# A state-space layer and a low-rank layer on one core: convolution products set one or two at a time among output products

## The chip, the cores and the metric

The kernel runs on one NeuronCore of a Trainium2 chip. The metric is the device time in microseconds of one execution; lower is better. TensorE multiplies matrices (PE in the profile, PEld for its loads of weights), VectorE (DVE), ScalarE (ACT) and GpSimd (POOL) work on elements, SyncE (SP) issues transfers between HBM and the on-chip memory. Each engine runs its own instructions in the order in which they are written, and waits on semaphores for the others.

## The reference

The input x has 32 batches, 64 channels and 1024 times. Two residual layers follow each other. The first is a long convolution along time, one response per channel; the second is a linear layer of 1024 to 1024 with a low-rank part that is chosen by each batch's label.

```python
def _L0_cond_ref(u, log_dt, C, log_A_real, A_imag, D, length):
    K = _get_kernel(log_dt, C, log_A_real, A_imag, Lq)     # [64, 1024]
    ...
    y = jnp.fft.irfft(uf * kf[None], n=n)[..., :Lq]        # causal convolution with K
    y = y + u * D[:, None]
    mask = (jnp.arange(Lq)[None, :] < length[:, None]).astype(u.dtype)
    return y * mask[:, None, :]

def _L1_cond_ref(input, weight, bias, lora_A, lora_B, labeler_index):
    base = jnp.einsum('bsi,oi->bso', input, weight) + bias
    labelers_A = lora_A[labeler_index]
    ax = jnp.einsum('bsi,bir->bsr', input, labelers_A)
    delta = jnp.einsum('bsr,or->bso', ax, lora_B)
    return base + delta * LORA_SCALING

x = x + _L0_cond_ref(x, ...)
x = x + _L1_cond_ref(x, ...)
```

## The kernel before, in words

**Tiling.** The 64 channels ("heads") go in 16 groups of 4. A group has 4 x 32 = 128 rows of x (head, batch), and time is cut into 8 blocks of 128. `step(g, j, pair)` is written for each engine, and `pipeline` calls it for g = 0 to 15 (a hardware loop in the middle). There is no scheduler: the order on each engine is the order in the code.

**The convolution** of a head multiplies Toeplitz blocks of its response (`t_sb`) with the transposed x of the group (`u`). Both are split into a high and a low half, so three products replace one. Per block distance d there are three products of 256 or 224 columns (d = 0 and 1), or a double one (t_h with u's two halves) and a single one (d from 2 to 7, from 384 and 192 columns down to 64 and 32): 18 products per head, which accumulate in the PSUM bank of the head (`p_conv`). `convolve` first waits for `s_ul` (the low half of u, made by GpSimd), `s_tl` (the low half of the head's Toeplitz blocks, made by VectorE) and `s_cm` (the bank is read out).

**The linear layer** multiplies x1, the first layer's result in two halves (`x1_h`, `x1_l`), with the weights (`wt_h`, `wt_l`) into three PSUM banks, `p_out`, part 0 (384 columns, of which 160 are the low-rank layer's first products), part 1 and part 2 (400 each). `second(g, j, part)` runs 8 blocks of 3 products, 24 per part. After part 0, VectorE selects and sums the label's 32 values (`choose_ax`: four instructions), TensorE transposes them (`transpose_ax`), ScalarE copies them, and `update(g, part)` adds the low-rank product and the bias to each part.

**A step of TensorE** before the change: part 0 of group g; convolutions of heads 0 and 1 of group g + 1; `transpose_ax(g)`; convolutions of heads 2 and 3; update of part 0; part 1; update of part 1; transposes of x for group g + 2 (into the banks of heads 0 and 1); `sum_states(g + 3)` for a later response; part 2; update of part 2.

**The other engines in a step.** ScalarE: waves and decays for group g + 3; `copy_low_y(g + 1, 0)` (heads 0 and 1 of the convolution); copy of the transposed ax; `copy_low_y(g + 1, 1)` (heads 2 and 3); result of part 0 (`finish`); `high_x1(g + 1)` in two halves; high Toeplitz blocks of heads 0 and 1 of group g + 2; result of part 1; `evacuate_x(g + 2)`, which writes `u` and `xt`; high blocks of heads 2 and 3; result of part 2. VectorE: `phases(g + 3)`; `choose_ax(g)`; `powers_of_w(g + 3)`; mask, residual and low half of x1 for group g + 1; low Toeplitz blocks of group g + 2; response of group g + 3. GpSimd: two pieces for a later response and `low_u(g + 2)`, which waits for `xt` and sets `s_ul`. There is one buffer of `u`: it is written for group g + 2 only when all four convolutions of group g + 1 are done.

Of the kernel before, what the change touches and what calls it, by code (L numbers as in the profile page):

```python
# [2 lines left out]

# [17 lines left out]
NB = L // P  # L21
# [32 lines left out]
def build(nc, x, length, labeler, log_dt, C, log_A_real, A_imag, D, weight, bias, lora_A, lora_B, out):  # L54
    with ExitStack() as ctx:
# [6 lines left out]
        def sem(name):  # L62
            return ctx.enter_context(nc.semaphore(name))
# [144 lines left out]
        s_conv = sem("s_conv")  # L208
# [7 lines left out]
        s_axp = sem("s_axp")  # L216
# [12 lines left out]
        def wait(eng, s, v):  # L229

            if not (isinstance(v, int) and v <= 0):
                eng.wait_ge(s, v)

        def known(v, lo, hi):

            return not isinstance(v, int) or lo <= v < hi

        def uses(ahead, j, pair):

            return pair + (j + ahead) // 2 + 1  # L240

        def pipeline(eng, step):


            for g in range(2):
                step(g, g % 2, g // 2)
            with eng.Fori(1, 6) as pair:
                for j in range(2):
                    step(2 * pair + j, j, pair)
            for g in range(12, GROUPS):  # L250
                step(g, g % 2, g // 2)
# [541 lines left out]
        @block.tensor  # L793
        def _(pe):
            T = nc.tensor

            def transpose_x(g, j, uses_):
                pe.wait_ge(s_x_in[j], 16 * uses_)
                wait(pe, s_cm, 2 * (g - 1) + 1)
                for k in range(NB):  # L800
                    last = T.transpose(p_x[:, k, :], x_tok[:, j, k * P:(k + 1) * P], ident[:, :])  # L801
                last.then_inc(s_xtr, 1)

            def convolve(g, h):

                pe.wait_ge(s_ul, g + 1)
                pe.wait_ge(s_tl, GH * g + h + 1)
                if h % 2 == 0:
                    wait(pe, s_cm, 2 * (g - 1) + h // 2 + 1)
                both = p_conv[:, h, 2 * B:W_ + LOW].rearrange("p (i c) -> p i c", i=2)  # L810
                for d in range(NB):
                    o, n = p_conv[:, h, d * B:W_], W_ - d * B
                    t_h, t_l = (t_sb[:, h, part, d * P:(d + 1) * P] for part in range(2))
                    u_h, u_l = u[:, h, 0, 0:n], u[:, h, 1, 0:n]
                    if d < 2:
                        T.matmul(o, t_h, u_h, start=(d == 0), stop=False)  # L816
                        T.matmul(o, t_h, u_l, start=False, stop=False)  # L817
                    else:
                        T.matmul(both[:, :, (d - 2) * B:], t_h, u[:, h, :, 0:n], start=False, stop=False,  # L819
                                 skip_group_check=True)  # L820
                    last = T.matmul(o, t_l, u_h, start=False, stop=(d == NB - 1))  # L821
                last.then_inc(s_conv, 1)

            def sum_states(g):
                pe.wait_ge(s_coef, g + 1)
                wait(pe, s_k_copy, g)
                for h in range(GH):
                    last = T.matmul(p_kk[:, h * Q:(h + 1) * Q], coef[:, h, :], fine[:, h, :], start=True, stop=True)  # L828
                last.then_inc(s_ksum, 1)

            def project(j, part, k):
                at, n = PARTS[part]
                o, cols = p_out[:, part, 0:n], slice(at, at + n)
                xh, xl = x1_h[:, j, k, :], x1_l[:, j, k, :]
                T.matmul(o, xh, wt_h[:, k, cols], start=(k == 0), stop=False)  # L835
                T.matmul(o, xh, wt_l[:, k, cols], start=False, stop=False)  # L836
                return T.matmul(o, xl, wt_h[:, k, cols], start=False, stop=(part == 0 and k == NB - 1))  # L837

            def second(g, j, part):
                wait(pe, s_out, 3 * (g - 1) + part + 1)  # L840
                for k in range(NB):
                    if part == 0 and k in (0, NB // 2):
                        pe.wait_ge(s_x1l, 2 * g + 1 + k // (NB // 2))
                    last = project(j, part, k)
                if part == 0:
                    last.then_inc(s_axp, 1)

            def transpose_ax(g):
                pe.wait_ge(s_ax4, g + 1)
                T.transpose(p_ax_t, ax4[:, :, :].rearrange("p a r -> p (a r)"), ident[:, :]).then_inc(s_axtr, 1)  # L850

            def update(g, part):
                pe.wait_ge(s_ax4t, g + 1)
                at, n = PARTS[part]
                skip = AR if part == 0 else 0
                T.matmul(p_out[:, part, skip:n], ax4t[:, :], b4[:, at + skip - AR:at + n - AR],  # L856
                         start=False, stop=True, skip_group_check=(part == 0)).then_inc(s_main, 1)

            def step(g, j, pair):
                second(g, j, 0)  # L860
                if known(g + 1, 0, GROUPS):
                    convolve(g + 1, 0)
                    convolve(g + 1, 1)
                if known(g + 2, 0, GROUPS):
                    pe.wait_ge(s_k_copy, g + 3)
                if not known(g + 1, 0, GROUPS):
                    second(g, j, 1)
                transpose_ax(g)
                if known(g + 1, 0, GROUPS):
                    convolve(g + 1, 2)  # L870
                    convolve(g + 1, 3)
                    update(g, 0)
                    second(g, j, 1)
                    update(g, 1)
                    if known(g + 2, 0, GROUPS):
                        transpose_x(g + 2, j, uses(2, j, pair))
                    if known(g + 3, 0, GROUPS):
                        sum_states(g + 3)
                    second(g, j, 2)
                else:  # L880
                    second(g, j, 2)
                    update(g, 0)
                    update(g, 1)
                update(g, 2)

            def transpose_w(ob):
                pe.wait_ge(s_w_diag[ob], 1)
                for k in range(NB):
                    last = T.transpose(p_w[ob][:, k, :], w_raw[ob][:, k * P:(k + 1) * P], ident[:, :])  # L889
                last.then_inc(s_w_tr[ob], 1)  # L890

            def transpose_par(first, end):
                for i in range(first, end):
                    last = T.transpose(p_par[:, i * H:(i + 1) * H], z[:, i, :], ident[0:H, 0:H])
                last.then_inc(s_par_t, 1)

            pe.wait_ge(s_const, 2)
            transpose_w(0)
            transpose_w(1)
            pe.wait_ge(s_z, 1)  # L900
            transpose_par(0, 3)
            transpose_x(0, 0, 1)
            pe.wait_ge(s_w_mid, 1)
            transpose_w(2)
            pe.wait_ge(s_z, 2)
            transpose_par(3, 5)
            pe.wait_ge(s_w_mid, 2)
            transpose_w(3)
            pe.wait_ge(s_xt, 1)
            transpose_w(4)  # L910
            sum_states(0)
            for ob in range(5, NB):
                pe.wait_ge(s_w_l, ob - 4)
                transpose_w(ob)
            sum_states(1)
            pe.wait_ge(s_w_l, 6)
            convolve(0, 0)
            pe.wait_ge(s_bl, 2)
            for k in range(NB):
                last = T.transpose(in_p_out[:, k, :], b_rep[:, k, :, :].rearrange("p a r -> p (a r)"), ident[:, :])  # L920
            last.then_inc(s_b_tr, 1)
            for h in range(1, GH):
                convolve(0, h)
            pe.wait_ge(s_cm, 1)
            transpose_x(1, 1, 1)
            sum_states(2)
            pe.wait_ge(s_al, 1)
            pe.wait_ge(s_w_l, NB)
            pe.wait_ge(s_b4, 1)
            pipeline(pe, step)  # L930


# [19 lines left out]
```

## Time and profile before

| | |
|---|---|
| median of 3 runs | 460.11 us (458.37 to 462.44) |
| profiled execution, time | 459.41 us |
| profiled execution, span from first to last instruction | 457.6 us |
| TensorE busy | 393.8 us (86% of the span), 2701 products |
| VectorE busy | 311.4 us (68%) |
| ScalarE busy | 217.0 us (47%) |
| GpSimd busy | 95.0 us (21%) |
| mean granted TensorE clock | 0.937 |

The first 82 us prepare the weights, the responses of the first groups and the first convolution; 16 steps follow, up to about 447 us. Records of products overlap, since they are pipelined: their distance from start to start is their cost, not their length. Busy time of the whole run mixes the preparation and the steps, so the steps are read by themselves.

### The profile page before, as it was taken

Reading aid. Unit: us, or ns where it says so; the run is one execution under the profiler, and the core shown is the slowest. Engines: PE = TensorE matmul, PEld = TensorE weight load, DVE = VectorE, ACT = ScalarE, POOL = GpSimd, SP = SyncE. Lnnn points to the kernel's source line nnn. Section 1 sums busy time; section 2 is a strip of 40 time slices with the busy share of each in tenths; the row PEclk is TensorE's granted clock in tenths of the full one; section 3 lists DMA queues with packets and bytes.
Section 4 is the critical chain, followed back from the end, with each engine's and each line's share of the span. In section 5 each row is a group of like instructions: output and inputs, shape, how many; then the busy total and the mean of one; then the engine's idle time right before and its main releaser. Section 6 shows DMA issues by size and latency. Waiting matters only on the chain.

```text
span 457.6 us, 7515 instructions
## 1 busy us (share of the span) xinstructions
PE 393.8 (86%) x2701; PEld 387.4 (85%) x2701; DVE 311.4 (68%) x563; ACT 217.0 (47%) x307; POOL 95.0 (21%) x95
## 2 busy tenths in 40 slices
PE   0363280999999999999999999999999999999990
PEld 0252280999999999999999999999999999999990
DVE  6849679667786867787777777878687767363310
ACT  1276537345446554564547364736473737070201
POOL 2360304204030312222222222222222202020000
PEclk9757595799999999999999999999999999999997
DMA  5957251503526261616161617162616251611011
GB/s 152 224 114 197 86 185 44 179 10 110 169 95 183 70 206 58 219 53 218 57 218 58 210 65 210 67 200 70 205 65 203 68 179 72 174 58 47 1 46 46
DMA packets 25050, 55.95 MB, mean 122 GB/s; under 512 B 11464, under 2 KB 11720, under 8 KB 25032
## 3 DMA queue, kind: packets, MB, share of 16 engines
q1 hardware_dynamic: 24676, 55.69, 39.6%
q8 instruction: 11, 0.18, 0.2%
q10 hardware_dynamic: 356, 0.02, 0.0%
q14 instruction: 7, 0.06, 0.0%
HBM read 47.02 MB, written 8.68 MB: 122 GB/s over the span
## 4 chain that ended last, share of the span: by engine, by line
PE 84%; DMA 6%; ACT 5%; DVE 1%; SPq 1%; issue 1%; ACTq 0%; DVEq 0%
PE p_out L835 16%; PE p_out L836 15%; PE p_out L837 15%; PE p_conv L819 13%; PE p_conv L821 10%; DMA x_tok<-in_x 4%; PE p_conv L816 4%; PE p_conv L801 3%; PE p_conv L817 3%; PE p_out L856 2%; DMA t_raw<-k_rows 2%; PE p_k L828 1%; ACT L417 1%; PE p_conv L889 1%; ACT t_sb L436 1%
## 5 line engine op out<-in xcount | busy, mean ns | idle before, releaser
L835 PE MATMUL p_out<-wt_h,x_h 128*128 128x400 f32 (+1 forms) x384 | 133.7, 348 | 0.0
L836 PE MATMUL p_out<-wt_l,x_h 128*128 128x400 f32 (+1 forms) x384 | 132.2, 344 | 0.0
L837 PE MATMUL p_out<-wt_h,x_l 128*128 128x400 f32 (+1 forms) x384 | 131.7, 343 | 0.0
L821 PE MATMUL p_conv<-u,t_sb 128*128 128x256 f32 (+7 forms) x512 | 121.3, 252 | 0.0
L617 DVE TENSOR_TENSOR t_sb<-t_raw,t_sb 128x1024 fp32r<-128x1024 f32 x64 | 95.3, 1530 | 28.1 <-ACT t_sb L436 28.1
L821 PEld LDWEIGHTS p_conv<-u,t_sb 128*128 128x128 f32 x512 | 98.9, 193 | 0.0
L819 PE MATMUL p_conv<-u,t_sb 128*128 128x384 f32 (+5 forms) x384 | 91.9, 313 | 0.0
L348 POOL TENSOR_TENSOR u<-xt,u 128x1024 fp32r<-128x1024 f32 x16 | 38.4, 2398 | 178.9 <-ACT xt L430 178.9
L819 PEld LDWEIGHTS p_conv<-u,t_sb 128*128 128x128 f32 x384 | 73.7, 192 | 0.0
L835 PEld LDWEIGHTS p_out<-wt_h,x_h 128*128 128x128 f32 x384 | 72.9, 190 | 0.6
L836 PEld LDWEIGHTS p_out<-wt_l,x_h 128*128 128x128 f32 x384 | 72.8, 190 | 0.0
L837 PEld LDWEIGHTS p_out<-wt_h,x_l 128*128 128x128 f32 x384 | 72.7, 189 | 0.0
L436 ACT ACTIVATE t_sb<-t_raw 128x1024 fp32r<-128x1024 f32 x64 | 64.3, 1055 | 2.6 <-DMA t_raw<-k_rows 2.6
L442 ACT ACTIVATE low_y<-p_conv 128x384 f32<-128x384 f32 x32 | 15.6, 486 | 72.3 <-PE p_conv L821 72.3
L816 PE MATMUL p_conv<-u,t_sb 128*128 128x256 f32 (+1 forms) x128 | 39.5, 308 | 0.0
L626 DVE TENSOR_TENSOR low_y<-p_conv,low_y 128x384 f32<-128x384 f32 x32 | 17.8, 556 | 30.9 <-ACT low_y L442 30.8
L817 PE MATMUL p_conv<-u,t_sb 128*128 128x256 f32 (+1 forms) x128 | 35.7, 279 | 0.0
L422 ACT ACT_TABLE_LOAD x15 | 19.2, 1283 | 33.7 <-DVE whole L592 29.4
L828 PEld LDWEIGHTS p_k<-wave,coef 128*32 128x32 f32 x128 | 5.6, 117 | 32.4 <-DVE coef L604 30.0
L448 ACT ACTIVATE x_h<-x 128x512 fp32r<-128x512 f32 x32 | 19.4, 633 | 28.3 <-DVE x L641 28.3
L828 PE MATMUL p_k<-wave,coef 128*32 128x32 f32 x128 | 7.4, 204 | 29.5 <-DVE coef L604 29.5
L598 DVE TENSOR_TENSOR wave<-wave,decay 128x384 f32<-128x384 f32 x16 | 10.0, 627 | 32.8 <-ACT decay L417 26.3
(156 smaller groups left out, 513.0 us busy)
## 6 DMA issues: line engine op xcount, KB each, us to landing
t_raw<-k_rows SPq DMA_DIRECT2D x64, 512.0 KB, 10.4
x_tok<-in_x SPq DMA_DIRECT2D x16, 512.0 KB
out_x<-out_sb SPq DMA_DIRECT2D x15, 512.0 KB
t_raw<-in_L_cond_weight SPq DMA_DIRECT2D x4, 512.0 KB, 13.0
w_in<-in_L_cond_weight SPq DMA_DIRECT2D x2, 512.0 KB, 20.0
a_raw<-in_L_cond_lora_A SPq DMA_DIRECT2D x5, 128.0 KB, 5.3
x_tok<-in_L_cond_weight SPq DMA_DIRECT2D x1, 512.0 KB, 21.0
out_sb<-in_L_cond_weight SPq DMA_DIRECT2D x1, 512.0 KB, 21.4
```

Of the source, the lines that this page charges most:

```text
L348: nc.gpsimd.tensor_tensor(by_head(1), xt[:, j, :, :].rearrange("p k (h b) -> p h k b", h=GH), by_head(0).bitcast(F32), ALU.subtract).then_ ...
L422: nc.scalar.activation(wave[:, :, :], whole[:, :, :], ACT.Sin, scale=TWO_PI).then_inc(s_sin, 1)
L436: nc.scalar.activation(t_sb[:, h, 0, :], t_raw[:, h, ::-1], ACT.Copy).then_inc(s_th, 1)
L448: nc.scalar.activation(x1_h[:, j, half, :], x1[:, half, :], ACT.Copy).then_inc(s_x1h, 1)
L617: V.tensor_tensor(t_sb[:, h, 1, :], t_raw[:, h, ::-1], t_sb[:, h, 0, :].bitcast(F32), ALU.subtract).then_inc(s_tl, 1)
L816: T.matmul(o, t_h, u_h, start=(d == 0), stop=False)
L817: T.matmul(o, t_h, u_l, start=False, stop=False)
L819: T.matmul(both[:, :, (d - 2) * B:], t_h, u[:, h, :, 0:n], start=False, stop=False, skip_group_check=True)
L821: last = T.matmul(o, t_l, u_h, start=False, stop=(d == NB - 1))
L835: T.matmul(o, xh, wt_h[:, k, cols], start=(k == 0), stop=False)
L836: T.matmul(o, xh, wt_l[:, k, cols], start=False, stop=False)
L837: return T.matmul(o, xl, wt_h[:, k, cols], start=False, stop=(part == 0 and k == NB - 1))
```

## The change

The convolution becomes a generator, `head_products`, which gives way after each product. `second` takes such a generator (`beside`) and draws from it behind each of its own products: one product of the convolution after the first, two after the second, one after the third, and one more after each second block. A part has 24 products and two heads have 36, and the draws are 8 x 4 + 4 = 36, so two heads are used up at the end of a part. Part 0 of group g now runs among heads 0 and 1 of group g + 1, part 1 among heads 2 and 3. Both updates, of part 0 and of part 1, come after part 1. The other engines' orders stay as they are; the semaphores and the waits keep their meaning.

```diff
             def convolve(g, h):
+                for _ in head_products(g, h):
+                    pass
+
+            def head_products(g, h):
                 pe.wait_ge(s_ul, g + 1)
                 pe.wait_ge(s_tl, GH * g + h + 1)
...
                     if d < 2:
                         T.matmul(o, t_h, u_h, start=(d == 0), stop=False)
+                        yield
                         T.matmul(o, t_h, u_l, start=False, stop=False)
...
+                    yield
                     last = T.matmul(o, t_l, u_h, start=False, stop=(d == NB - 1))
-                last.then_inc(s_conv, 1)
+                    if d == NB - 1:
+                        last.then_inc(s_conv, 1)
+                    yield
...
-            def project(j, part, k):
+            def project(j, part, k, beside):
...
                 T.matmul(o, xh, wt_h[:, k, cols], start=(k == 0), stop=False)
+                next(beside, None)
                 T.matmul(o, xh, wt_l[:, k, cols], start=False, stop=False)
+                next(beside, None)
+                next(beside, None)
                 return T.matmul(o, xl, wt_h[:, k, cols], start=False, stop=(part == 0 and k == NB - 1))
...
-                    last = project(j, part, k)
-                if part == 0:
-                    last.then_inc(s_axp, 1)
+                    last = project(j, part, k, beside)
+                    if part == 0 and k == NB - 1:
+                        last.then_inc(s_axp, 1)
+                    next(beside, None)
+                    if k % 2 == 1:
+                        next(beside, None)
+                for _ in beside:
+                    pass
...
             def step(g, j, pair):
-                second(g, j, 0)
                 if known(g + 1, 0, GROUPS):
-                    convolve(g + 1, 0)
-                    convolve(g + 1, 1)
+                    second(g, j, 0, chain(head_products(g + 1, 0), head_products(g + 1, 1)))
+                else:
+                    second(g, j, 0)
...
                 transpose_ax(g)
                 if known(g + 1, 0, GROUPS):
-                    convolve(g + 1, 2)
-                    convolve(g + 1, 3)
+                    second(g, j, 1, chain(head_products(g + 1, 2), head_products(g + 1, 3)))
                     update(g, 0)
-                    second(g, j, 1)
                     update(g, 1)
```

In the changed file the lines of part products 835, 836 and 837 are 844, 846 and 849; those of the convolution 816, 817, 819 and 821 are 821, 823, 825 and 828; 801, 828, 850 and 856 are 802, 837, 867 and 873.

TensorE at the start of part 0 of step 1, before the change; behind the last update of the step before come only products of part 0:

```order
L837 MATMUL p_out<-wt_h,x_l 128x400
L856 MATMUL p_out<-b,ax4t 128x400 [waits s_ax4t]
L835 MATMUL p_out<-wt_h,x_h 128x384 [waits s_x1l,s_out]
L836 MATMUL p_out<-wt_l,x_h 128x384
L837 MATMUL p_out<-wt_h,x_l 128x384
```

The same place after the change:

```order
L849 MATMUL p_out<-wt_h,x_l 128x400
L873 MATMUL p_out<-b,ax4t 128x400 [waits s_ax4t]
L844 MATMUL p_out<-wt_h,x_h 128x384 [waits s_x1l,s_out]
L821 MATMUL p_conv<-u,t_sb 128x256 [waits s_cm,s_tl,s_ul]
L846 MATMUL p_out<-wt_l,x_h 128x384
L823 MATMUL p_conv<-u,t_sb 128x256
L828 MATMUL p_conv<-u,t_sb 128x256
```

The convolution's first product, with its three waits, moved from behind part 0's 24 products to behind the first of them.

TensorE around the transpose of ax, before the change:

```order
L821 MATMUL p_conv<-u,t_sb 128x64
L819 MATMUL p_conv<-u,t_sb 128x2x32
L821 MATMUL p_conv<-u,t_sb 128x32
L850 MATMUL p_k<-ident,ax 128x128 [waits s_ax4,s_k_copy]
L816 MATMUL p_conv<-u,t_sb 128x256 [waits s_cm,s_tl,s_ul]
```

The same place after the change (L849 is the last product of part 0):

```order
L828 MATMUL p_conv<-u,t_sb 128x64
L849 MATMUL p_out<-wt_h,x_l 128x384
L825 MATMUL p_conv<-u,t_sb 128x2x32
L828 MATMUL p_conv<-u,t_sb 128x32
L867 MATMUL p_k<-ident,ax 128x128 [waits s_ax4,s_k_copy]
L844 MATMUL p_out<-wt_h,x_h 128x400
L821 MATMUL p_conv<-u,t_sb 128x256 [waits s_cm,s_tl,s_ul]
```

Between part 0's last product and the transpose stood all 36 products of two heads; two of them are left there.

## Rows read from the trace of the kernel before

**Rows 1.** Middle stretch: length; busy PE, PEld, DVE, ACT, POOL; clock; DMA share, GB/s.

```profile
245.60:269.00 23.40, 23.40 (x165) 23.15 (x165) 17.87 (x30) 12.85 (x19) 5.65 (x5) 1.00 0.40 135
```

**Rows 2.** TensorE in order of time, one step: start, length, line, output<-inputs, tile, count.

```profile
236.87 0.35 PE L856 MATMUL p_out<-b,ax4t 128*128 128x224 f32 x1
237.06 0.35 PE L835 MATMUL p_out<-wt_h,x_h 128*128 128x400 f32 x1
...
241.42 0.35 PE L856 MATMUL p_out<-b,ax4t 128*128 128x400 f32 x1
241.60 1.03 PE L801 MATMUL p_conv<-ident,x_tok 128*128 128x128 f32 x8
...
242.94 0.45 PE L835 MATMUL p_out<-wt_h,x_h 128*128 128x400 f32 x1
...
247.44 0.34 PE L856 MATMUL p_out<-b,ax4t 128*128 128x400 f32 x1
247.62 0.34 PE L835 MATMUL p_out<-wt_h,x_h 128*128 128x384 f32 x1
...
251.79 0.28 PE L816 MATMUL p_conv<-u,t_sb 128*128 128x256 f32 x1
...
255.97 0.33 PE L850 MATMUL p_k<-ident,ax 128*128 128x128 f32 x1
...
260.32 0.35 PE L856 MATMUL p_out<-b,ax4t 128*128 128x224 f32 x1
```

**Rows 3.** A product and two weight loads inside a head's convolution, by time.

```profile
252.66 0.25 PE L821 MATMUL p_conv<-u,t_sb 128*128 128x192 f32 x1
252.66 0.19 PEld L819 LDWEIGHTS p_conv<-u,t_sb 128*128 128x128 f32 x1
252.77 0.19 PEld L821 LDWEIGHTS p_conv<-u,t_sb 128*128 128x128 f32 x1
```

**Rows 4.** ScalarE, then GpSimd, by time, after the convolution; in brackets idle time before.

```profile
260.51 0.49 ACT L442 ACTIVATE low_y<-p_conv 128x384 f32<-128x384 f32 x1 [3.55 <-PE p_conv L821]
...
263.07 1.23 ACT L448 ACTIVATE x_h<-x 128x512 fp32r<-128x512 f32 x2 [1.82 <-DVE x L641]
264.21 2.00 ACT L436 ACTIVATE t_sb<-t_raw 128x1024 fp32r<-128x1024 f32 x2
...
266.49 1.02 ACT L427 ACTIVATE u<-p_conv 128x1024 fp32r<-128x1024 f32 x1
267.40 1.02 ACT L430 ACTIVATE xt<-p_conv 128x1024 f32<-128x1024 f32 x1
...
245.31 2.40 POOL L348 TENSOR_TENSOR u<-xt,u 128x1024 fp32r<-128x1024 f32 x1 [9.04 <-ACT xt L430]
...
268.50 2.40 POOL L348 TENSOR_TENSOR u<-xt,u 128x1024 fp32r<-128x1024 f32 x1 [10.29 <-ACT xt L430]
```

**Rows 5.** Around `choose_ax` of step 14 by time; and the phases' end in step 7.

```profile
415.21 0.33 PE L837 MATMUL p_out<-wt_h,x_l 128*128 128x384 f32 x1
415.59 0.33 DVE L651 TENSOR_TENSOR ax_sel<-p_out,half_hot 128x160 f32<-128x160 f32 x1 [1.75 <-PE p_out L837]
...
416.66 0.19 DVE L660 TENSOR_TENSOR ax<-ax 128x32 f32<-128x32 f32 x1
...
252.96 1.06 DVE L592 TENSOR_TENSOR whole<-turns_h,whole 128x384 f32<-128x384 f32 x1
```

**Rows 6.** Stretches around stops of TensorE (columns as in rows 1); one low-clock product.

```profile
38.80:41.20 2.40, 0.00 (x0) 0.00 (x0) 2.30 (x5) 1.02 (x1) 0.00 (x0) 1.00 1.03 256
54.30:58.30 4.00, 3.94 (x23) 3.88 (x24) 3.20 (x9) 0.00 (x0) 0.00 (x0) 0.50 0.12 35
80.90:85.60 4.70, 4.70 (x21) 4.64 (x22) 3.80 (x8) 1.28 (x1) 1.37 (x2) 0.50 0.18 52
446.90:450.80 3.90, 0.00 (x0) 0.00 (x0) 0.00 (x0) 0.78 (x2) 0.00 (x0) 1.00 0.15 22
...
82.79 0.32 PE p_out L835
```

More of the change, by code:

```diff
@@ L2 @@
 from contextlib import ExitStack
+from itertools import chain
 import concourse.bass as bass
@@ L835, in project, with second @@
                 T.matmul(o, xh, wt_h[:, k, cols], start=(k == 0), stop=False)
+                next(beside, None)
                 T.matmul(o, xh, wt_l[:, k, cols], start=False, stop=False)
+                next(beside, None)
+                next(beside, None)
                 return T.matmul(o, xl, wt_h[:, k, cols], start=False, stop=(part == 0 and k == NB - 1))
-            def second(g, j, part):
+            def second(g, j, part, beside=iter(())):
                 wait(pe, s_out, 3 * (g - 1) + part + 1)
```

## The prediction

> **What bounds the kernel now.** I looked first at the table by stretch, then at TensorE's instructions in order of time through one whole step, then at the other engines between the same two moments. In the middle of the run TensorE is busy for every microsecond of a step, at the full granted clock [rows 1]; the waits of the other engines cost nothing, and only TensorE's own order and time matter. A step lasts 23.45 us, from one update of part 0 to the next (236.87 to 260.32), and [rows 2] give its pieces: 0.19 us update, 4.36 us part 1 (237.06 to 241.42), 0.18 us update, 1.34 us transposes of x and state sums, 4.50 us part 2, 0.18 us update, 4.17 us part 0 (247.62 to 251.79), 4.18 us of convolutions of heads 0 and 1, and from 255.97 the small transpose of ax with heads 2 and 3 up to 260.32. There is no gap in it, so a wait that the new order brings is added in full, and it can be paid for only by faster products.
>
> **Are the products faster one among the other?** In the convolution the loads of weights set the pace of short products. At 252.66 a product of 192 columns starts, and in the same moment the load for the product after it; the next load starts at 252.77, 0.11 us later, which is the time of one load where loads stand in a row [rows 3]. So the load of a product starts when the product ahead of it starts, never sooner, and each product costs the longer of its own streaming and the next one's load (0.11 us). Such a sum does not depend on the order: a long product (0.174 us, 4.17 us / 24) ahead of a short one is 0.174 + 0.11 us, in a row or apart. I take 0 for this part. Its bound below: if each load hid behind a long product, a head would cost only its streaming. The 128x400 products stream 400 columns in 0.1817 us (4.36 us / 24), and a head has 3 x (256 + 224 + ... + 32) = 3456 columns, 1.57 us instead of 2.09 (4.18 / 2); that saves 0.52 us x 4 heads x 15 steps = 31 us. Its bound above: 0.01 us for each change from one stream to the other, 72 a step, 11 us; no row shows such a change to cost anything.
>
> The Trainium skill (TensorE: Matmul & The Clock Gate, Part 2, the step on LDWEIGHTS) says that TensorE's queue is a partial reorder window, from which weight loads are pulled ahead of products in flight if they go to the background buffer. If that went several loads deep, the short loads would vanish among the long products, and the sum would be the 31 us less named above; the rows show a depth of one.
>
> **The new wait for low u.** The change puts the first product of head 0 behind the first product of part 0. It needs s_ul, the low half of u for the next group, which GpSimd makes. Let E be the moment when the convolution of the last head ends, which in the rows is the start of the update at 260.32. From E on this chain runs, whatever TensorE does: ScalarE copies low_y at 260.51; VectorE makes x1 from it; ScalarE takes x1_h at 263.07, then the two high blocks of T at 264.21, part 1's result, u at 266.49 and xt at 267.40; GpSimd subtracts from 268.50 for 2.40 us, to 270.90 [rows 4]. That is E + 10.58 us; in the step before it is 247.71 - 236.87 = 10.84 us, the larger end. With 0.02 us for the signal I take E + 10.6. ScalarE's order is not changed, so transposes of x that end sooner move nothing: u stands behind x1_h and the T blocks on its queue.
>
> Today TensorE has 10.75 us until part 0 starts (260.32 + 0.19 + 4.36 + 0.18 + 1.34 + 4.50 + 0.18) and another 4.17 us of part 0 before it asks for low u: the cover is 14.9 us and the wait does not show. After the change part 1 lies ahead of E, and part 0 no longer stands ahead of the question. What is left between E and the first convolution product is 0.19 + 0.18 + 1.34 + 4.50 + 0.18 + 0.17 = 6.56 us. The wait is 10.6 - 6.56 = **4.04 us**. Behind it on TensorE's queue stands all of part 0, so nothing fills it. It occurs where a step's convolution needs a u made in the step before: groups 1 to 14, 14 times (step 0 finds its u from the preamble, step 15 has no convolution). 14 x 4.04 = 56.6 us. The chain goes round (E, low u, products, next E), so no wait is won back later. The bounds are 4.0 and 4.3 us each, 56 to 60 us.
>
> **The wait for ax.** Today 4.18 us of heads 0 and 1 lie between part 0's last product and the transpose of ax, and cover VectorE's selection. Now two short products do. The row where VectorE was idle prices the chain: part 0's last product starts at 415.21 and streams to about 415.39; VectorE selects at 415.59, and its last subtraction ends at 416.66 + 0.19 = 416.85 [rows 5], 1.46 us after the stream. Two products of 0.11 us cover 0.22; 1.24 is idle, and the transpose's weights are ax itself, so their 0.11 us of load stand open too: **1.35 us**, in 15 steps (0 to 14), 20 us. VectorE is free at that time: its phases of the next-but-two group end at 252.96 + 1.06 = 254.02, that is 17.2 us after the E at 236.87, and part 0's last product now ends 10.6 + 8.2 us after it. Update and copy of ax have all of part 1 as cover. The wait for the kernel copy stands before the same transpose and asks for something finished long before, 0. The later low half of x1 has room: it is ready before the high blocks of T that stand behind it, while part 0 starts at E + 6.4.
>
> **The clock.** Through the steps, in which TensorE never stops, the granted clock is at 2.4 GHz. Where it stopped at that level, the clock fell to 1.2 GHz 2.4 us into the stop (38.8 to 41.2) and 3.9 us into the last one (446.9 to 450.8). After it had begun again it stayed low for 4.0 us (54.3 to 58.3) and 4.7 us (80.9 to 85.6), and a 384-column product took 0.32 us [rows 6] instead of 0.174. A stop of 4.04 us is longer than both, so I expect a fall in nearly each. At the low level half the time is lost: 2.0 to 2.35 us. Part of the low stretch can lie inside the stop, so I take the lower end, **2.0 us**, 14 times: 28 us. The ax wait of 1.35 us is shorter than both; I take no fall there.
>
> **Sum.** 56.6 + 20.3 + 28 = 104.9 us on a span of 457.6 us: 562.5 us, and with the 1.8 us that the profiled execution's time (459.41) has beside its span, **564 us**. That execution lies 0.7 us under the median of 460.11, too little to correct for.
>
> **Rivals.**
> (a) The clock holds. Then 28 us go: 536 us. For it: the 3.9 us row shows that nearly 4 us can pass at the high level. Against it: the other stop fell after 2.4 us. 0.17.
> (b) The clock falls at the ax waits too, or stays low longer: 15 x 2.0 = 30 us more, 594 us. For it: two stops in each step instead of none; against it: no row shows a fall in a gap so short. 0.10.
> (c) Loads are hidden one among the other, waits as above: 564 - 31 = 533 us. Against it the starts of loads in [rows 3]. 0.06. This is the Trainium skill's rule at more than a depth of one (page and part as above).
> (d) Not slower: the same hidden loads, 31 us or 2.1 us a step, and waits that stay under this. It decides only if low u and ax together cost below 2.1 us a step, that is, if low u were ready by E + 7.3 us instead of 10.6. With no wait at all it would give 428 us; the order of ScalarE's queue excludes most of it. 0.02.
> Left over is 0.03, for a wait for low u that is shorter since VectorE starts at once on each piece (3 us each, 14 x 1.04 = 15 us less: 549 us).
>
> **How the numbers follow.** My sum's chance is 0.62. The range holds (a) and (c) and goes to within 6 us of (b): 530 to 588 us. Faster by over 1% 0.01, within 1% (about what three runs between 458.37 and 462.44 can tell from nothing) 0.01, slower 0.98.
>
> **What would show it.** TensorE's first convolution product of a step waits about 4 us, released by GpSimd's subtraction; the transpose of ax about 1.3 us, released by VectorE; steps last some 30.8 us (23.45 + 4.04 + 1.35 + 2.0); the clock over the middle lies near 0.91 instead of 1.00 (5 to 6 us of 30.8 at the low level); products' starts, at the full clock, are 0.17 to 0.18 us apart behind long ones, 0.11 behind short ones. It is wrong if the pair of a long and a short product takes less than 0.28 us at the full clock, if the wait for low u is under 3 us, or if the clock stays at 1.00.

## The result and the profile after

The changed kernel takes 564.89 us (median of 4 runs, 564.35 to 565.35) against 460.13 us before (4 runs): 1.227 times as long, 95% interval 1.222 to 1.233. Its profiled execution has a span of 563.5 us and a mean granted clock of 0.914. The forecast was 564 us.

One step, from E (the update of part 0 behind the last head) to the next E, in the table by stretch (columns as in [rows 1]), and then its two stops and the stretches between them:

```profile
288.88:319.62 30.74, 25.35 (x168) 24.74 (x166) 17.77 (x30) 12.76 (x18) 5.38 (x4) 0.94 0.31 103
288.88:295.46 6.58, 6.58 (x47) 6.18 (x45) 5.34 (x9) 4.49 (x8) 0.00 (x0) 1.00 0.13 37
295.46:299.30 3.84, 0.16 (x1) 0.00 (x0) 2.10 (x2) 3.84 (x5) 2.17 (x1) 1.00 0.22 71
299.30:299.70 0.40, 0.00 (x0) 0.01 (x1) 0.40 (x1) 0.38 (x2) 0.18 (x1) 0.50 0.06 20
299.70:302.70 3.00, 2.98 (x11) 3.00 (x12) 2.87 (x5) 0.94 (x1) 0.00 (x0) 0.50 0.00 0
302.70:309.39 6.69, 6.69 (x49) 6.69 (x48) 2.91 (x6) 2.33 (x3) 2.10 (x2) 1.00 0.56 163
```

A step lasts 30.74 us where it lasted 23.45 [rows 2], and TensorE is busy for 25.35 of them. The clock is at the high level up to 0.4 us before the first stop's end, at the low level for 3.0 us of work behind it, and then high again.

TensorE in order of time through the same step (brackets: idle time before, and who ended it):

```profile
288.88 0.54 PE L873 MATMUL p_out<-b,ax4t 128*128 128x224 f32 x2
289.26 1.03 PE L802 MATMUL p_conv<-ident,x_tok 128*128 128x128 f32 x8
...
290.59 0.45 PE L844 MATMUL p_out<-wt_h,x_h 128*128 128x400 f32 x1
...
295.28 0.34 PE L844 MATMUL p_out<-wt_h,x_h 128*128 128x384 f32 x1
299.72 0.55 PE L821 MATMUL p_conv<-u,t_sb 128*128 128x256 f32 x1 [4.10 <-POOL u L349]
...
309.28 0.26 PE L828 MATMUL p_conv<-u,t_sb 128*128 128x32 f32 x1
310.83 0.30 PE L867 MATMUL p_k<-ident,ax 128*128 128x128 f32 x1 [1.29 <-DVE ax L661]
310.94 0.45 PE L844 MATMUL p_out<-wt_h,x_h 128*128 128x400 f32 x1
...
319.62 0.54 PE L873 MATMUL p_out<-b,ax4t 128*128 128x224 f32 x2
```

Part 0's first product starts at 295.28 and the first convolution product at 299.72: the wait for low u. The convolution's last product of head 1 starts at 309.28, the transpose of ax at 310.83: the wait for ax. The chain from E to low u on ScalarE and GpSimd answers to [rows 4]:

```profile
291.71 1.23 ACT L449 ACTIVATE x_h<-x 128x512 fp32r<-128x512 f32 x2 [1.82 <-DVE x L642]
292.85 2.00 ACT L437 ACTIVATE t_sb<-t_raw 128x1024 fp32r<-128x1024 f32 x2
...
295.13 1.01 ACT L428 ACTIVATE u<-p_conv 128x1024 fp32r<-128x1024 f32 x1
296.03 1.02 ACT L431 ACTIVATE xt<-p_conv 128x1024 f32<-128x1024 f32 x1
...
297.13 2.35 POOL L349 TENSOR_TENSOR u<-xt,u 128x1024 fp32r<-128x1024 f32 x1 [15.60 <-ACT xt L431]
```

GpSimd ends at 299.48, that is E + 10.60 us, though the transposes of x that u is copied from are done by E + 1.7 us (part 2 starts behind them at 290.59) instead of by E + 6.1 (242.94 in [rows 2]). In the list of waits over the whole run (total us, times, longest) the two waits stand with their full count:

```profile
PE p_conv L821 <- POOL u L349: 56.7, 14, 4.4
...
PE p_k L867 <- DVE ax L661: 19.3, 15, 1.3
```

Weight loads in the mixed order, at the high clock:

```profile
304.03 0.19 PEld L844 LDWEIGHTS p_out<-wt_h,x_h 128*128 128x128 f32 x1
304.14 0.19 PEld L828 LDWEIGHTS p_conv<-u,t_sb 128*128 128x128 f32 x1
304.32 0.19 PEld L846 LDWEIGHTS p_out<-wt_l,x_h 128*128 128x128 f32 x1
304.43 0.19 PEld L825 LDWEIGHTS p_conv<-u,t_sb 128*128 128x128 f32 x1
```

They start 0.11 us apart where a short product streams and 0.18 us apart where a long one does. In blocks it is the same: 0.11 us for the short products of [rows 3], and 4.36 us / 24 = 0.18 us for the 400-column and 4.17 us / 24 = 0.17 us for the 384-column products of [rows 2]. No load is hidden any deeper.

### The profile page after: what moved, and what is told of

It reads as the page before. It is cut to its first block and busy times, and to the rows that moved or that the text cites. A ratio compares the mean times of both kernels' runs of the same rounds, so it can differ in the third digit from the quotient of the medians.

```text
span 563.5 us, 7515 instructions
## 1 busy us (share of the span) xinstructions
PE 423.3 (75%) x2701; PEld 411.9 (73%) x2701; DVE 310.4 (55%) x563; ACT 217.6 (39%) x307; POOL 94.4 (17%) x95
## 3 DMA queue, kind: packets, MB, share of 16 engines
HBM read 47.02 MB, written 8.68 MB: 99 GB/s over the span
## 5 line engine op out<-in xcount | busy, mean ns | idle before, releaser
L846 PE MATMUL p_out<-wt_l,x_h 128*128 128x400 f32 (+1 forms) x384 | 144.5, 376 | 0.0
L849 PE MATMUL p_out<-wt_h,x_l 128*128 128x400 f32 (+1 forms) x384 | 142.8, 372 | 0.0
L844 PE MATMUL p_out<-wt_h,x_h 128*128 128x400 f32 (+1 forms) x384 | 142.3, 371 | 0.0
L828 PE MATMUL p_conv<-u,t_sb 128*128 128x256 f32 (+7 forms) x512 | 130.8, 256 | 0.0
L825 PE MATMUL p_conv<-u,t_sb 128*128 128x384 f32 (+5 forms) x384 | 107.2, 283 | 0.0
L828 PEld LDWEIGHTS p_conv<-u,t_sb 128*128 128x128 f32 x512 | 103.0, 201 | 0.0
L821 PE MATMUL p_conv<-u,t_sb 128*128 128x256 f32 (+1 forms) x128 | 41.9, 328 | 56.7 <-POOL u L349 56.7
L849 PEld LDWEIGHTS p_out<-wt_h,x_l 128*128 128x128 f32 x384 | 76.6, 200 | 0.0
L846 PEld LDWEIGHTS p_out<-wt_l,x_h 128*128 128x128 f32 x384 | 76.5, 199 | 0.0
L825 PEld LDWEIGHTS p_conv<-u,t_sb 128*128 128x128 f32 x384 | 76.2, 198 | 0.0
L821 PEld LDWEIGHTS p_conv<-u,t_sb 128*128 128x128 f32 x128 | 28.3, 221 | 61.2 <-issue 43.8
L652 DVE TENSOR_TENSOR ax_sel<-p_out,half_hot 128x160 f32<-128x160 f32 x16 | 5.2, 324 | 68.4 <-PE p_out L849 68.4
L823 PE MATMUL p_conv<-u,t_sb 128*128 128x256 f32 (+1 forms) x128 | 39.4, 308 | 0.0
## 6 DMA issues: line engine op xcount, KB each, us to landing
t_raw<-k_rows SPq DMA_DIRECT2D x64, 512.0 KB, 10.6
```

## The experiments

All are edits of the changed kernel; one adds products whose results nobody reads, and none leaves work out. "Before" ran beside each on the same chip (460.0 to 461.3 us).

**Part 1 alone in mixed order.** Part 0 and heads 0 and 1 go back into blocks:

```diff
+                second(g, j, 0)
                 if known(g + 1, 0, GROUPS):
-                    second(g, j, 0, chain(head_products(g + 1, 0), head_products(g + 1, 1)))
-                else:
-                    second(g, j, 0)
+                    convolve(g + 1, 0)
+                    convolve(g + 1, 1)
```

> Only part 1 stands among heads 2 and 3; part 0 and heads 0 and 1 are in blocks of their own again. My theory (two waits and the clock, nothing else): part 0's 4.17 us lie again between E and the question for low u, at E + 6.4 + 4.17 = 10.57 us against 10.6 us when low u is there, so a wait of 0 to 0.2 us a step; ax is covered by heads 0 and 1; clock 1.00: 459 to 463 us. Rival 1 (the mixed order itself slows products, half of the loss per part): about 512 us. Rival 2 (loads hidden among long products): 15 us less than before, 445 us.

Measured: 524.88 us (ratio 1.141, 1.136 to 1.145). My expectation was off by 64 us, and none of the three theories gave this time. The wait for low u is nearly gone, as expected (0.5 us at most). In its place stands a wait for ax of up to 3.4 us, which I had put at nothing. The list of waits of this kernel, and VectorE (then TensorE's transpose) in the step whose E is at 273.27:

```profile
PE p_k L867 <- DVE ax L661: 36.9, 12, 3.4
...
PE p_conv L821 <- POOL u L349: 1.4, 6, 0.5
```

```profile
282.42 3.71 DVE L618 TENSOR_TENSOR t_sb<-t_raw,t_sb 128x1024 fp32r<-128x1024 f32 x2 [1.75 <-ACT t_sb L437]
286.06 0.27 DVE L611 COPY k_raw<-p_k 32x128 f32<-32x128 f32 x1
...
289.17 1.06 DVE L593 TENSOR_TENSOR whole<-turns_h,whole 128x384 f32<-128x384 f32 x1
290.16 0.31 DVE L652 TENSOR_TENSOR ax_sel<-p_out,half_hot 128x160 f32<-128x160 f32 x1
...
291.19 0.19 DVE L661 TENSOR_TENSOR ax<-ax 128x32 f32<-128x32 f32 x1
...
291.54 0.45 PE L867 MATMUL p_k<-ident,ax 128*128 128x128 f32 x1 [2.97 <-DVE ax L661]
```

VectorE's queue is a second chain that starts at E: low blocks of T, the response, the phases to E + 17.0 us, and only then the selection of ax, which ends at E + 18.1. Part 0 had ended long before (E + 10.5). With part 1 ahead of E, TensorE reaches the transpose at E + 15.2 instead of some 19 us and stands until 18.3. The prediction had this row (254.02, 17.2 us after E, [rows 5]) and used it for the full change alone, where part 0 ends later still. The clock also fell 11 times, 55 us at the low level in all.

**Part 1 alone, ax selected first.** The same kernel with VectorE's phases moved behind its selection of ax, to test that reading:

```diff
-                if known(g + 3, 0, GROUPS):
-                    phases(g + 3)
                 choose_ax(g)
                 if known(g + 3, 0, GROUPS):
+                    phases(g + 3)
                     powers_of_w(g + 3)
```

> Part 1 alone among heads 2 and 3, with VectorE's selection of ax put ahead of its phases for a later response. My theory of why that kernel took 525 us instead of 461: the phases end 17 us after E, behind the low blocks of T, and the selection of ax stood behind them, so TensorE waited 3 us and the clock fell. With the selection first it starts near E + 13.3 us, ends at E + 14.7, and the transpose asks at E + 15.1: no wait, clock 1.00, some 0.3 us a step left for low u: 463 to 465 us. Rival (the cause is the mixed part 1 itself): 515 us or more.

Measured: 471.88 us (1.023, 1.020 to 1.026). The wait for ax is gone and the clock is at the high level through all steps: 53 of the 64 us are explained. Some 7 us more than expected are left. Most of them is again the next thing in VectorE's queue, now late because the phases moved back: the transposes of x, which go into the banks of heads 0 and 1, waited in five steps until VectorE had read these banks out. From one transpose of x to the next these five steps take 24.96 to 25.39 us and the others 23.50 to 23.66, about 9 us together.

```profile
PE p_conv L801 <- DVE x L633: 6.4, 5, 1.4
```

**Part 0 alone in mixed order.** Heads 2 and 3, the update of part 0 and part 1 stand as before the change:

```diff
-                    second(g, j, 1, chain(head_products(g + 1, 2), head_products(g + 1, 3)))
+                    convolve(g + 1, 2)
+                    convolve(g + 1, 3)
                     update(g, 0)
+                    second(g, j, 1)
```

> Only part 0 stands among heads 0 and 1; heads 2 and 3, update of part 0 and part 1 are in the order of before. My theory: the question for low u comes at E + 10.75 + 0.17 = 10.92 us, after low u at 10.6, so no wait there; the ax wait stays, 15 x 1.45 us = 22 us: 481 us, clock 1.00 in the steps. Rival 1 (mixed order itself): about 512 us. Rival 3 (a stop of 1.4 us also brings the clock down, 1.5 us each): 504 us and a clock near 0.95.

Measured: 485.62 us (1.057, 1.051 to 1.062). No wait for low u is left, the wait for ax stands 15 times, 1.3 us at most, and the clock never falls in the steps (1.00 from 100 to 460 us). So a stop of 1.3 us did not bring it down here, and the ax wait costs its own length: 25.6 us measured, 22 expected; 2.3 us of the 25.6 lie ahead of step 0, whose part 0 starts at 83.76 us instead of 81.46.

```profile
PE p_k L867 <- DVE ax L661: 19.3, 15, 1.3
```

```profile
100.00:460.00 360.00, 341.86 (x2341) 335.59 (x2340) 242.28 (x405) 174.09 (x250) 67.19 (x47) 1.00 0.35 115
```

**The same with ax transposed behind head 2.** This takes the last wait away and leaves the mixed order of one part by itself (the edit against the kernel with part 0 alone):

```diff
+                if known(g + 1, 0, GROUPS):
+                    convolve(g + 1, 2)
...
                 transpose_ax(g)
                 if known(g + 1, 0, GROUPS):
-                    convolve(g + 1, 2)
                     convolve(g + 1, 3)
```

> Only part 0 stands among heads 0 and 1, and the transpose of ax comes behind head 2 instead of ahead of it, so that head 2's 2.1 us cover VectorE's selection. No wait should be left: low u is asked for at E + 10.9 us, ax is ready 1.5 us after part 0. What is left is the mixed order by itself, in one part. My theory (order is free, at most 0.05 to 0.1 us a step): 460 to 462 us. Rival 1 (mixed order costs): above 465 us. Rival 2 (loads hidden among long products): 445 us.

Measured: 462.68 us, ratio 1.0027 (0.9997 to 1.0056): no difference that can be told. A step, and the middle of the run, by stretch:

```profile
263.10:286.61 23.51, 23.51 (x167) 23.23 (x166) 17.19 (x29) 12.76 (x18) 5.43 (x4) 1.00 0.38 133
100.00:440.00 340.00, 339.88 (x2347) 335.05 (x2346) 240.90 (x403) 174.35 (x248) 67.11 (x47) 1.00 0.38 122
```

TensorE is busy throughout, and the step of 23.51 us is 0.06 us longer than before; others take up to 23.71 us, and over all 16 steps it is 1.5 us. The order of products brings no gain and next to no loss.

**The change with ax transposed later.** The transpose stands behind the third block of part 1 (`small` is the wait for the kernel copy and the transpose):

```diff
+                    if within is not None and k == 2:
+                        within()
...
-                    second(g, j, 1, chain(head_products(g + 1, 2), head_products(g + 1, 3)))
+                    second(g, j, 1, chain(head_products(g + 1, 2), head_products(g + 1, 3)), small)
```

> The change, with the transpose of ax moved behind the third block of part 1, so that some 3 us of products cover VectorE's selection. My theory: only the ax wait goes, 15 x 1.45 = 22 us: 543 us; the wait for low u stays at 4.1 us and the clock falls once a step. Rival 1 (mixed order itself): 565 us unchanged.

Measured: 555.9 us (1.206, 1.200 to 1.212), 9 us less than the change instead of 22. The ax wait is gone; the wait for low u is what it was. The rest fits the clock. Of this kernel, the wait and two stretches:

```profile
PE p_conv L821 <- POOL u L349: 56.6, 14, 4.4
```

```profile
297.50:304.30 6.80, 6.21 (x24) 6.24 (x25) 6.36 (x10) 1.60 (x3) 1.71 (x3) 0.50 0.18 51
304.30:328.20 23.90, 20.41 (x142) 19.85 (x141) 11.50 (x21) 11.22 (x17) 3.73 (x3) 1.00 0.33 118
```

The low level lasts 6.8 us here, 6.2 of them under work, where the change's lasted 3.4 us. Ten of the 14 falls are of this length, and 82 us are spent at the low level between the first fall and the last, against 48. Half of the 34 us more is 17, at most, since part of it lies inside the stops; that is enough for the 13 us that are missing, but it was not shown by a run. Why the low level lasted longer when there was less stopping was not tried and stays open.

**The change with its wait filled.** 22 products of 384 columns that nobody reads are put ahead of part 0 in steps 1 to 14, into the bank that part 0's first product then clears:

```diff
+                if part == 0 and not (isinstance(g, int) and g in (0, GROUPS - 1)):
+                    for _ in range(22):
+                        T.matmul(p_out[:, 0, 0:384], wt_h[:, 0, 0:P], wt_h[:, 0, 0:384], start=True, stop=True)
```

> The change, with 22 products of 384 columns (3.8 us at the full clock) that compute nothing of use put ahead of part 0 in steps 1 to 14, so that TensorE works through most of the wait for low u. My theory: the wait itself is not shorter, but the clock stays at 1.00 and the 1.5 us a step that the low level costs are saved: 565 - 14 x 1.5 = 544 us. Rival 4 (the clock's fall costs nothing, or does not come from the stop): 565 us or more.

Measured: 545.55 us (1.185, 1.180 to 1.189), 19.3 us less than the change with 308 products more. By stretch, and in the waits:

```profile
100.00:500.00 400.00, 379.43 (x2533) 371.14 (x2532) 236.04 (x391) 169.31 (x242) 67.08 (x47) 1.00 0.32 102
```

```profile
PE p_k L870 <- DVE ax L661: 19.3, 15, 1.3
...
PE p_conv L821 <- POOL u L349: 3.6, 11, 0.6
```

The clock holds, and low u is there no sooner (E + 10.58 us, 260.22 with E at 249.64): the useless work takes the wait's place. So the clock's share of the loss is 19 to 21 us, and it comes from the stop.

**The change with u written early.** ScalarE's `evacuate_x` moves from behind part 1's result to behind part 0's:

```diff
                 finish(g, j, pair, 0)
+                if known(g + 2, 0, GROUPS):
+                    evacuate_x(g + 2, j)
                 if known(g + 1, 0, GROUPS):
                     high_x1(g + 1, 1 - j)
...
                 if known(g + 2, 0, GROUPS):
-                    evacuate_x(g + 2, j)
                     high_blocks(g + 2, 2)
```

> The change, with ScalarE writing u and xt directly after part 0's result, ahead of x1_h and the high blocks of T. Low u should then be there near E + 6.0 us; the low blocks of T come some 0.7 us later and are next late, near E + 6.8 us against the question at 6.56. My theory: the wait for low u falls from 4.2 to about 0.3 us and with it the fall of the clock; the ax wait of 1.45 us stays: 459 + 22 + 4 = 485 us, clock 1.00 in the steps. Rival 1 (mixed order itself): above 540 us.

Measured: 510.13 us (1.107, 1.102 to 1.113). The wait for low u and the falls of the clock are gone, so ScalarE's queue was what delayed low u. I had put the next wait, for the low blocks of T, at 0.3 us; it is 1.3 us, 14 times.

```profile
PE p_k L868 <- DVE ax L662: 19.3, 15, 1.3
PE p_conv L822 <- DVE t_sb L619: 17.8, 14, 1.3
```

GpSimd and VectorE of this kernel, E at 265.53:

```profile
269.08 2.40 POOL L349 TENSOR_TENSOR u<-xt,u 128x1024 fp32r<-128x1024 f32 x1 [8.69 <-ACT xt L431]
```

```profile
269.56 3.08 DVE L648 TENSOR_TENSOR x_l<-x,x_h 128x512 fp32r<-128x512 f32 x2 [0.63 <-ACT x_h L449]
272.56 4.62 DVE L619 TENSOR_TENSOR t_sb<-t_raw,t_sb 128x1024 fp32r<-128x1024 f32 x4
```

The two subtractions of x1's low half now meet GpSimd's subtraction and take 3.08 us instead of 1.29, and all behind them is 1.8 us later, part 0's own start by 0.3 us too. The Trainium skill (SBUF — State Buffer, Who interferes with whom) says that VectorE and GpSimd share a port pair as an exclusive lock, for which a VectorE instruction with two inputs in SBUF (the on-chip memory) contends with a GpSimd instruction that reads SBUF, and that the loser stands until the other's instruction ends. The rows agree: 271.48, where GpSimd ends, plus 1.29 is 272.77; VectorE ends at 272.64. The kernel before shows the same meeting at another place, so it could have been read ahead:

```profile
263.74 1.29 DVE L646 TENSOR_TENSOR x_l<-x,x_h 128x512 fp32r<-128x512 f32 x2
265.29 2.36 DVE L617 TENSOR_TENSOR t_sb<-t_raw,t_sb 128x1024 fp32r<-128x1024 f32 x2 [0.26 <-ACT t_sb L436]
269.40 3.71 DVE L617 TENSOR_TENSOR t_sb<-t_raw,t_sb 128x1024 fp32r<-128x1024 f32 x2 [1.75 <-ACT t_sb L436]
```

Two low blocks of T take 2.36 us alone and 3.71 us where GpSimd's subtraction runs (268.50 to 270.90, [rows 4]); 270.90 plus 2.36 is 273.26, and VectorE ends at 273.11.

**Both cures.** u early and ax late, so that mainly the mixed order of both parts is left:

> The change with both cures: ScalarE writes u and xt early and the transpose of ax stands behind the third block of part 1. What is left is the mixed order of products alone. My theory: 459 to 466 us (up to 0.3 us of wait a step for the low blocks of T), clock 1.00. Rival 1 (mixed order itself costs): above 500 us. Rival 2 (loads hidden among long products): up to 31 us below before, 430 to 445 us.

Measured: 487.95 us (1.058, 1.055 to 1.062), clock 1.00 in the steps. The step is 25.34 us (from a first convolution product at 263.40 to the next at 288.74), 1.89 us over before: 1.29 us of wait for the low blocks of T, 0.2 us until x1's low half lets part 0 start, the rest weight loads that stand open behind these waits and some 0.1 us for the mixed order.

```profile
263.40 0.39 PE L822 MATMUL p_conv<-u,t_sb 128*128 128x256 f32 x1 [1.24 <-DVE t_sb L619]
...
287.01 0.45 PE L845 MATMUL p_out<-wt_h,x_h 128*128 128x384 f32 x1
288.74 0.39 PE L822 MATMUL p_conv<-u,t_sb 128*128 128x256 f32 x1 [1.29 <-DVE t_sb L619]
```

Low u is no longer in the list of waits. No order with part 1 ahead of E was found that beats the kernel before; TensorE had no gap there to give.

## Why the prediction was right, and where not

The sum for one step was 4.04 + 1.35 + 2.0 = 7.39 us; the step is 7.29 us longer.

- **Order of products: 0.** Right to within 0.1 us a step. A step's mixed part 1 with heads 2 and 3 takes 8.68 us (310.94 to 319.62), against 4.36 + 4.27 in blocks [rows 2]. The mixed part 0 by itself is some 0.1 us a step. The rival of hidden loads falls: loads start one product ahead here too. What the Trainium skill (TensorE: Matmul & The Clock Gate, Part 2, the step on LDWEIGHTS) says of loads pulled ahead of running products shows in these rows as one load.
- **Wait for low u: 4.04 us.** The mechanism and its 14 places are right, and E + 10.6 us is met. From TensorE's stop, 295.46, to the product at 299.72 it is 4.26 us: 0.24 instead of 0.02 us pass between GpSimd's end (299.48) and the product. The load of the product's weights stands behind the same wait, and the sum counted such an open load for ax but not here. The low clock is not the reason, as the kernel with its wait filled needs 0.25 us at the high clock (260.22 to 260.47). 14 x 4.26 = 59.6 us.

```profile
257.81 2.41 POOL L349 TENSOR_TENSOR u<-xt,u 128x1024 fp32r<-128x1024 f32 x1 [15.52 <-ACT xt L431]
...
260.47 0.36 PE L821 MATMUL p_conv<-u,t_sb 128*128 128x256 f32 x1 [0.25 <-POOL u L349]
```

- **Wait for ax: 1.35 us.** It is 1.44 us (309.39, where the last product of head 1 has streamed, to 310.83); with 0.02 us more behind the transpose than before, 15 times 1.46 is 21.9 us. That VectorE is free by then held.
- **Clock: 2.0 us.** This is the term that was mis-sized. The clock does fall once in each of 14 steps, but it fell 3.8 us into the stop (295.46 to 299.30) and was low for 3.0 us of work, not 4.0. The stretch from 299.72 to 309.39 takes 9.67 us instead of 8.18 at full clock (4.17 + 4.18 less the first product): 1.49 us, 14 times 20.9. The useless products gave back 19.3. So 3.4 us of a step lie at the low level, not 5 to 6, and the clock over the middle (100 to 530 us) is 0.94, not 0.91. The two rows I had taken, 4.0 and 4.7 us, followed stops of over 13 us. No fall came from the ax wait, as taken.
- **Sum.** 59.6 + 21.9 + 20.9 = 102.4 us; from the first product of part 0 in step 0 to the last updates it is 467.40 us after (84.76 to 552.16) and 364.77 before (81.46 to 446.23), 102.6 more. The other 3.3 us of the span's 105.9 lie in the preparation, where the code is the same and the first product of part 0 started between 81.5 and 85.6 us in these traces. So the clock's 7 us less were made up by the other two terms (4.6 us) and by chance in the preparation; the closeness of 564 to 564.89 is better than its terms.

The rivals: (a), the clock holds, is excluded by the clock's rows; (b), falls at the ax waits, by part 0 alone; but a low level of 6.8 us did occur, in the kernel with ax late (10 of 14 falls) and in that with part 1 alone (5 of 11). (c) and (d) fall with the loads. An earlier low u, which was left over, did not occur (E + 10.60 us).

## What to carry to other kernels

Before mixing two streams on a full engine, ask what each block was covering: here the mixed order was worth nothing by itself, and moving part 1 ahead of the convolution's end took the cover from a chain of 10.6 us on three other engines. Follow each chain that starts at the same event, not the first alone; with low u in time, another wait was late by up to 3.4, 1.4 and 1.3 us in three of the kernels here. A stop of some 4 us in TensorE cost a third more than its length through the clock. So curing a stop can give back more than its own time (with part 1 alone 53 us for 36.9 us of waits), and filling it gives back the clock's share only (19.3 us). Where a second stop stays, curing the first can give back less than its own time (9 us for 22).

## What the runs showed of the hardware that was not expected

- Stops of 1.3 us in each step left the granted clock at 1.00; stops of some 3 us (11 falls beside 12 waits) and of 4.1 us (14 of 14) brought it to the low level, for 3.4 or for 6.8 us. In the change all 14 were of 3.4 us; with ax late, which stopped less, 10 of 14 were of 6.8 us (82 us low in all against 48).
- VectorE's two 128x512 subtractions took 3.08 us where they met one subtraction of GpSimd, and 1.29 us alone.
